# RMS sums inside the last attention pairs, an up matmul among the logits, and router gates spread by 32-row tiles

### What is the reference?

```python
def rmsnorm(x, g):                       # over the 64 channels of a pixel
    n = jnp.sqrt(jnp.sum(x * x, axis=1, keepdims=True))
    return x / jnp.maximum(n, 1e-12) * g[None, :, None, None] * 8.0

# linear attention: context = k v^T per head, out = context q, then w_out
out = jnp.einsum('oc,bchw->bohw', w_out, out) + b_out[None, :, None, None]
x = x + rmsnorm(out, g2)

t = to_tokens(x)                         # (16, 256, 64)
u = (t - mean(t)) / sqrt(var(t) + 1e-5)  # layer norm over the 64 channels
gate = softmax(mean(u, axis=0) @ Wr + br)          # (256 pixels, 8 experts)
h = relu(bn1(einsum('bfd,edh->bfeh', u, W1) + b1))
h = relu(bn2(einsum('bfeh,ehk->bfek', h, W2) + b2))
t = t + einsum('bfed,fe->bfd', einsum('bfeh,ehd->bfed', h, Wo) + bo, gate)
```

### What was edited?

- The sums of squares of quads 0, 1 and 2 are issued on TensorE ahead of, within and behind pair 6 (before: behind turn_round of pair 7, behind its context and behind its context_out). Floors, roots and rescales of these quads, and the centring of quads 0 and 1, are woven into the last two pairs on all three engines. The sums and variances use other PSUM banks.
- The first up matmul, `up0(0)`, stands between the logits of quads 1 and 2 (before: behind all logits).
- `gate0` has 32 columns for each half of the pixels, eight of them filled, and four copies of its transpose are made, one on each group of 32 partitions of `gT`. The eight spreads then use 32 rows each, one group after another, where they used 128 rows each.

```diff
--- before.py
+++ after.py
@@ -51,6 +51,7 @@
 WARM = 2
 LOG_EXP, SIGMOID, GELU = "natural_log_exp_and_others", "sigmoid_and_others", "gelu_and_others"
 GATE_BANKS = (7, 5, 4, 6)
+SUM_BANKS, VAR_BANKS = (0, 1, 0, 6), (1, 0, 7, 6)
 UP_BANKS = (0, 1, 2, 6)
 GATES_LATE = 2
 NT = PAIRS * HALF
@@ -206,7 +207,7 @@
         lg = sb("lg", [P, HALF, E0])
         lgm = sb("lgm", [P, HALF])
         lge = sb("lge", [P, HALF, E0])
-        gate0 = sb("gate0", [P, HALF * E0])
+        gate0 = sb("gate0", [P, HALF, 32])
         gT = sb("gT", [P, NPX])
         sc2d = IK[0:C, 0, 0, 0, 0:E0 * H0].rearrange("r (e n) -> r e n", e=E0)
 
@@ -313,7 +314,7 @@
         @block.gpsimd
         def _(pool):
             nc.gpsimd.memset(XP[:, :, :, :], 0.0).then_inc(g_pad, 1)
-            nc.gpsimd.memset(gT[:, :], 0.0).then_inc(g_pad, 1)
+            nc.gpsimd.memset(gate0[:, :, :], 0.0).then_inc(g_pad, 1)
 
 
             def copy_pair(p, u):
@@ -505,20 +506,39 @@
 
             def square_sums(q):
                 pe.wait_ge(a_zsq, 2 * q + 2)
-                if q >= 2:
-                    pe.wait_ge(v_ru, q - 1)
-                mm(bank(q % 2), w("blockones"), sq[:, q, :], start=True, stop=True).then_inc(p_ss, 1)
-
+                if q == 2:
+                    pe.wait_ge(v_ru, 1)
+                mm(bank(SUM_BANKS[q]), w("blockones"), sq[:, q, :], start=True, stop=True).then_inc(p_ss, 1)
+
+            def centred1(q):
+                pe.wait_ge(v_xa, q + 1)
+                centred(2 + q, q)
+
+            def variance1(q):
+                variance(1, q, q, VAR_BANKS[q])
+
+            pe.wait_ge(a_ek, PAIRS)
+            square_sums(0)
             context(PAIRS - 2, 0)
+            square_sums(1)
             context_out(PAIRS - 2, 0)
             turn_round(PAIRS - 1, 1)
-            square_sums(0)
             output(PAIRS - 2, 0)
+            square_sums(2)
             context(PAIRS - 1, 1)
-            square_sums(1)
+            pe.wait_ge(v_q, PAIRS)
+            pe.wait_ge(a_v, PAIRS)
+            centred1(0)
+            centred1(1)
             context_out(PAIRS - 1, 1)
-            square_sums(2)
             output(PAIRS - 1, 1)
+            variance1(0)
+            square_sums(3)
+            centred1(2)
+            variance1(1)
+            centred1(3)
+            variance1(2)
+            variance1(3)
 
 
             def logits0(q):
@@ -528,25 +548,24 @@
                                   start=(p == 0), stop=(p == PAIRS - 1))
                 return last
 
+            def up0(m):
+
+                q, c = m // CH0, m % CH0
+                pe.wait_ge(v_xn, QUADS + q + 1)
+                if m > 0:
+                    pe.wait_ge(a_h1, 2 * m)
+                for i in range(2):
+                    own = slice(i * C, (i + 1) * C)
+                    mm(bank(i), w("w1")[own, c * P:(c + 1) * P], quad(XN[own, :], q), start=True, stop=True)\
+                        .then_inc(p_w1, 1)
+
             pe.wait_ge(s_w[2], 16)
-            pe.wait_ge(v_xa, 1)
-            centred(2, 0)
-            square_sums(QUADS - 1)
-            pe.wait_ge(v_xa, 2)
-            centred(3, 1)
-            variance(1, 0, 0, 6)
-            pe.wait_ge(v_xa, 3)
-            centred(4, 2)
-            variance(1, 1, 1, 7)
-            pe.wait_ge(v_xa, 4)
-            centred(5, 3)
-            pe.wait_ge(a_ln, QUADS + 1)
-            variance(1, 2, 2, 6)
-            pe.wait_ge(a_ln, QUADS + 2)
-            variance(1, 3, 3, 7)
             for q in range(QUADS):
                 pe.wait_ge(v_xn, QUADS + max(q + 1, 2))
                 last = logits0(q)
+                if q == 1:
+                    pe.wait_ge(a_ln, QUADS + 2)
+                    up0(0)
             last.then_inc(p_f, 1)
 
 
@@ -555,13 +574,16 @@
                 if step == 0:
                     pe.wait_ge(v_f, 1)
                     for j in range(HALF):
-                        last = mm(PS[0:E0, 6, j * P:(j + 1) * P], gate0[:, j * E0:(j + 1) * E0], w("ident"),
-                                  start=True, stop=True)
+                        for n in range(4):
+                            last = mm(PS[n * 32:(n + 1) * 32, 6, j * P:(j + 1) * P], gate0[:, j, :], w("ident"),
+                                      start=True, stop=True)
                 elif step == 1:
                     pe.wait_ge(v_f, 2)
-                    for x in range(E0):
-                        last = mm(PS[:, GATE_BANKS[x // 2], (x % 2) * NPX:(x % 2 + 1) * NPX],
-                                  w("ident")[:, x:x + 1].broadcast_to([P, P]), gT[:, :], start=True, stop=True)
+                    for x in range(2):
+                        for n in range(4):
+                            own, at = slice(n * 32, (n + 1) * 32), n * 32 + 2 * n + x
+                            last = mm(PS[:, GATE_BANKS[n], x * NPX:(x + 1) * NPX],
+                                      w("ident")[own, at:at + 1].broadcast_to([32, P]), gT[own, :], start=True, stop=True)
                 elif step == 2:
                     pe.wait_ge(a_gr, 2)
                     for x in range(E0):
@@ -581,17 +603,6 @@
 
             def variance_of(r):
                 variance(2, r, 0, 7)
-
-            def up0(m):
-
-                q, c = m // CH0, m % CH0
-                pe.wait_ge(v_xn, QUADS + q + 1)
-                if m > 0:
-                    pe.wait_ge(a_h1, 2 * m)
-                for i in range(2):
-                    own = slice(i * C, (i + 1) * C)
-                    mm(bank(i), w("w1")[own, c * P:(c + 1) * P], quad(XN[own, :], q), start=True, stop=True)\
-                        .then_inc(p_w1, 1)
 
             def mid0(m):
 
@@ -676,7 +687,6 @@
                                   stop=(part == 1))
                 last.then_inc(p_ik, 1)
 
-            up0(0)
             gates0(0)
             up0(1)
             gates0(1)
@@ -959,27 +969,34 @@
                     rows_of_k(p + 1, 1 - u)
                     soft_q(p + 2, u)
                     output(p)
-            rows_of_k(PAIRS - 1, 1)
-            output(PAIRS - 2)
-            output(PAIRS - 1)
-
-
             def inverse_norm(q):
                 act.wait_ge(v_ru, q + 1)
                 fn(sq[:, q, :], sq[:, q, :], ACT.Ln).then_inc(a_rln, 1)
                 act.wait_ge(a_rln, q + 1)
                 fn(sq[:, q, :], sq[:, q, :], ACT.Exp, scale=-0.5).then_inc(a_rr, 1)
 
-            for q in range(3):
-                inverse_norm(q)
-            for q in range(QUADS + 1):
-                if q < QUADS:
-                    squares(1, 2 + q, q, q)
-                if q == 0:
-                    inverse_norm(QUADS - 1)
-                if q > 0:
-                    log_of(1, q - 1, q - 1, 6 + (q - 1) % 2, eps[:, 1:2])
-                    inverse_root(1, q - 1, q - 1)
+            def squares1(q):
+                squares(1, 2 + q, q, q)
+
+            def deviation1(q):
+                log_of(1, q, q, VAR_BANKS[q], eps[:, 1:2])
+                inverse_root(1, q, q)
+
+            inverse_norm(0)
+            rows_of_k(PAIRS - 1, 1)
+            inverse_norm(1)
+            output(PAIRS - 2)
+            squares1(0)
+            inverse_norm(2)
+            squares1(1)
+            output(PAIRS - 1)
+            deviation1(0)
+            inverse_norm(3)
+            squares1(2)
+            deviation1(1)
+            squares1(3)
+            deviation1(2)
+            deviation1(3)
 
 
             act.wait_ge(v_lg, 1)
@@ -1264,21 +1281,11 @@
                     sums_of_k(p + 1, 1 - u)
                     transposed(p + 1, 1 - u)
                     max_q(p + 2, u)
-            for p in range(PAIRS - 2, PAIRS):
-                context(p, p % 2)
-                if p + 1 < PAIRS:
-                    soft_q(p + 1, 1)
-                context_out(p, p % 2)
-                if p + 1 < PAIRS:
-                    sums_of_k(p + 1, 1)
-                    transposed(p + 1, 1)
-
-
             rms = Chain(dve, v_rms, QUADS)
 
             def floored(q):
                 dve.wait_ge(p_ss, q + 1)
-                ts(sq[:, q, :], bank(q % 2), NORM_FLOOR ** 2, None, ALU.max).then_inc(v_ru, 1)
+                ts(sq[:, q, :], bank(SUM_BANKS[q]), NORM_FLOOR ** 2, None, ALU.max).then_inc(v_ru, 1)
 
             def rescaled(q):
                 dve.wait_ge(a_z, 2 * q + 2)
@@ -1286,14 +1293,27 @@
                 rms.link(stt(quad(Z, q), quad(Z, q), g28[:, :], sq[:, q, :], ALU.mult, ALU.mult))
                 tt(quad(X, q), quad(X, q), quad(Z, q), ALU.add).then_inc(v_xa, 1)
 
-            for q in range(3):
-                floored(q)
-            for q in range(QUADS):
-                rescaled(q)
-                if q == 0:
-                    floored(QUADS - 1)
-            for q in range(QUADS):
+            def scaled1(q):
                 scaled(1, q, q, 2 + q, lambda q: quad(XN, q))
+
+            floored(0)
+            context(PAIRS - 2, 0)
+            soft_q(PAIRS - 1, 1)
+            floored(1)
+            context_out(PAIRS - 2, 0)
```

(18 more changed lines are left out.)

### What did one profiled run look like?

How to read it: one execution, slowest core, us unless ns; L and a number is a source line. 1 busy time by engine, 2 the same in 40 slices (tenths; PEclk the granted TensorE clock), 3 DMA queues, 4 the chain that set the end, 5 groups by cost and what they waited for, 6 DMA issues and landing times.

```text
span 516.0 us, 8295 instructions
## 1 busy us (share of the span) xinstructions
PE 467.3 (91%) x3032; PEld 215.7 (42%) x3032; DVE 293.7 (57%) x440; ACT 280.3 (54%) x524; POOL 20.9 (4%) x41
## 2 busy tenths in 40 slices
PE   8589988598999988858999999999998999999996
PEld 3356554154333356633444444444343333333331
DVE  3757774533744657973777777668465333333433
ACT  4624652553445336776444444444476767777774
POOL 2100200000010011020000000000000000000000
PEclk9969998877999998998999999999999999999999
DMA  8200000000000000000000000000000000000000
GB/s 301 102 1 2 0 0 0 1 0 1 0 1 2 1 1 0 1 1 1 1 1 1 1 1 1 1 1 2 0 1 0 1 20 2 2 18 1 20 1 21
DMA packets 3070, 6.67 MB, mean 13 GB/s; under 512 B 224, under 2 KB 2400, under 8 KB 2912
## 3 DMA queue, kind: packets, MB, share of 16 engines
q1 hardware_dynamic: 3040, 6.24, 3.3%
HBM read 5.20 MB, written 1.05 MB: 12 GB/s over the span
## 4 chain that ended last, share of the span: by engine, by line
PE 68%; DVE 17%; ACT 7%; issue 6%; POOL 1%; DVEq 1%; ACTq 0%; POOLq 0%
PE PS L780 12%; PE PS L833 12%; PE PS L847 11%; PE PS L675 5%; DVE sq L1424 3%; PE PS L593 3%; PE PS L605 3%; PE PS L758 2%; PE PS L464 2%; PE PS L381 2%; PE PS L622 2%; PE PS L385 2%; DVE HT L1401 2%; DVE dist L1384 2%; PE PS L768 1%
## 5 line engine op out<-in xcount | busy, mean ns | idle before, releaser
L1424 DVE TENSOR_TENSOR sq<-PS,Z 128x1024 f32<-128x1024 f32 x72 | 88.1, 1225 | 39.4 <-PE PS L768 36.0
L1123 ACT ACTIVATE arena<-PS,W 128x512 f32<-128x512 f32 x128 | 77.5, 687 | 32.9 <-PE PS L833 32.8
L780 PE MATMUL PS<-sq,IK 128*64 128x256 f32 x576 | 78.8, 395 | 5.4 <-DVE sq L1424 2.8
L1492 DVE SCALAR_TENSOR_TENSOR arena<-PS,W,arena 128x512 f32<-128x512 f32 x32 | 24.0, 751 | 73.7 <-PE PS L847 70.9
L833 PE MATMUL PS<-XN,W 64*128 64x512 f32 x256 | 64.1, 616 | 0.5 <-ACT arena L1123 0.5
L847 PE MATMUL PS<-arena,W 128*64 128x512 f32 x256 | 62.2, 605 | 0.0
L1084 ACT ACTIVATE Z<-PS 128x512 f32<-128x512 f32 x72 | 42.9, 595 | 29.8 <-PE PS L758 14.9
L780 PEld LDWEIGHTS PS<-sq,IK 128*64 128x64 f32 x576 | 35.8, 137 | 32.8 <-DVE sq L1424 15.0
L1047 ACT ACTIVATE IK<-PS 128x512 f32<-128x512 f32 (+1 forms) x40 | 22.0, 554 | 43.8 <-PE PS L675 43.8
L833 PEld LDWEIGHTS PS<-XN,W 64*128 64x128 f32 x256 | 21.9, 186 | 40.0 <-ACT arena L1123 25.0
L1334 DVE SCALAR_TENSOR_TENSOR arena<-PS,nbi,arena 128x512 f32<-128x512 f32 x32 | 22.6, 746 | 21.7 <-PE PS L605 21.6
(11 more groups left out here) (167 smaller groups left out, 607.9 us busy)
## 6 DMA issues: line engine op xcount, KB each, us to landing
W<-pack SPq DMA_DIRECT2D x1, 1568.0 KB, 11.5
X<-x SPq DMA_DIRECT2D x4, 256.0 KB, 4.3
out<-X SPq DMA_DIRECT2D x4, 256.0 KB, 2.1
W<-pack SPq DMA_DIRECT2D x1, 776.0 KB, 8.4
W<-pack SPq DMA_DIRECT2D x1, 742.0 KB, 6.9
W<-pack SPq DMA_DIRECT2D x1, 419.5 KB, 5.3
s<-sel SPq DMA_DIRECT2D x1, 352.0 KB, 11.7
W<-pack SPq DMA_DIRECT2D x1, 192.0 KB, 2.5
```

Source lines behind the costliest of these rows:

```text
L780: last = mm(PS[i * C:(i + 1) * C, 7, u * NPX:(u + 1) * NPX], IK[:, u, i, h, k * C:(k + 1) * C], M[:, s, i, h, :], start=(k == 0 and h == 0 ...
L1123: fn(H[:, n % 8, :], bank(UP_BANKS[2 * c + i]), ACT.Gelu, bias=w("mb1")[:, 2 * e + c:2 * e + c + 1])\
L1424: tt(M[:, s, :, :, :], PS[:, 2 + 2 * s:4 + 2 * s, :].rearrange("r i (h n) -> r i h n", h=HALF), bc(hx[:, s, :, :], 2, HALF), ALU.mult).the ...
L1492: stt(zw[:, g % 2, :], bank(3 + g % 2), w("mb2")[:, g:g + 1], wrep[:, g % 2, :], ALU.add, ALU.mult)\
```

### How long did it take before?

| what | value |
|---|---|
| median of three runs | 514.93 us |
| the three runs | 514.93, 517.14, 514.66 us |
| profiled execution: its own time | 517.81 us |
| profiled execution: span of the core | 516.0 us |
| mean granted TensorE clock | 0.962 |
| TensorE busy | 467.3 us (91%) |
| VectorE busy | 293.7 us (57%) |
| ScalarE busy | 280.3 us (54%) |
| GpSimd busy | 20.9 us (4%) |

### Faster or slower?

Faster: a run takes 2.8% less time than it did.

The changed kernel took 501.65 us (median of four runs, 500.98 to 502.81) where the kernel before took 515.63 us beside it (514.66 to 517.14): 14.0 us less, a ratio of 0.9719 with a 95% interval of 0.9679 to 0.9759. A second set of six runs of the same kernel had a median of 501.83 us, where before took 518.14 us beside it, a ratio of 0.9669 (0.9630 to 0.9708). The gain was forecast as 9.5 us and measured as 14.0, 4.5 us more.

A forecast was written before the change was run, and what follows sets the result against it. The prediction saw no engine full, but a chain passing from engine to engine. Net 5.5 us to the logits, 3 us behind them and 1 us of half clock made about 9.5 us less: 505.5 us, between 502 and 509.5.

The forecast's parts named there:

- The stretch behind the last output: Last attention output to last router logits: only quad 3's chain (9 us) and logits (5 us) remain, 14 us instead of 22.1.
- 2.5 us back: Last two pairs: two sums of 1.1 us ahead of the last context, and delaying roots and rescales, cost 2.5 us.
- The gates' spread: Between logits and first mid matmul: overlapping 32-row matmuls cut the spread from 5.15 to about 1.5 us, 3.6 less.
- two terms: Logits to first mid matmul: net 3 us from spread and gates' turn, plus 1 us from a shorter half-clock stretch.
- The up matmul among the logits: Counted within the logits' 5 us; the softmax it no longer hides, with more gate-turn matmuls, returns about 0.5 us.
- The rest of the kernel: Behind the first mid matmul: the prediction's sum held no term for this part.

### Why was the prediction right in direction and short in size?

The kernel took 501.65 us, just below the range of 502 to 509.5 us: 14.0 us were gained where 9.5 were forecast. The main cause of the measured 14 us is the weave of the norm's sums, roots and centrings into attention's last two pairs. With the weave alone put back the kernel took 516.33 us (0.9941 of before), against 501.65 and 501.83 with it. Between the last attention output and the last logit 24.1 us stand without the weave and 13.3 with it. With TensorE's idle time filled by matmuls that nobody reads, and the weave still put back, the 24.1 became 19.4 at full clock. So in these traces about 6 us are a shorter chain and about 5 us are half clock that no longer comes. The Trainium skill's page "TensorE: Matmul & The Clock Gate", Part 1, says that the clock's default is throttled and that activity releases it; by that rule, the fillers' effect agrees: granted clock 1.00 from 92 to 104 us with them, 0.50 to 0.84 without.

**The stretch behind the last output was forecast well in its length.** It was to shrink from 22.1 to 14 us, with only the last quad's chain left; it measured 13.3. The reason given was the chain alone. But the 22.1 us had been measured with the clock at 0.70 to 0.87 from 92 to 108 us, and the 14 us were added up from rows at full clock, so what the clock gives back was in the difference without being named.

**The step that failed is "2.5 us back".** The last two pairs were charged with two sums of 1.1 us that now stand ahead of the last context, and with roots and rescales that delay the pair's own steps. But the kernel before has its three sums ahead of the last output too, two of them between the last context and that output. These two were moved within the stretch and not added to it. TensorE's timelines, before and changed:

```profile
81.95 2.08 PE L510 MATMUL PS<-sq,W 128*128 128x512 f32 x2
...
86.92 1.13 PE L510 MATMUL PS<-sq,W 128*128 128x512 f32 x2
...
89.51 1.10 PE L510 MATMUL PS<-sq,W 128*128 128x512 f32 x2 [1.07 <-DVE sq L1281]
```

```profile
85.52 1.12 PE L382 MATMUL PS<-X,W 128*128 128x512 f32 x2
87.49 1.12 PE L382 MATMUL PS<-X,W 128*128 128x512 f32 x2 [0.84 <-DVE X L1294]
```

The changed kernel has its three sums at 75.47, 78.44 and 82.55 us. New on TensorE in these pairs are only the two centrings above, of 1.1 us each, which the forecast did not name. They, the roots and the rescales went in part into waits: in the trace of before VectorE waited up to 4.56 us at a time here, ScalarE 5.47 us and TensorE 1.07 us. At full clock on both sides the two pairs took 14.46 us without the weave and 15.20 with it, so the cost is 0.7 us. What is more, the trace of before had 16.05 us in this place, for its clock was at 0.64 from 80 to 84 us, which the estimate did not count. Between the traces of before and changed the term is 0.85 us of gain, 3.4 us off.

**The gates' spread was forecast by the right mechanism.** It fell from 5.15 us to 1.09, forecast 1.5. That different groups of 32 rows work at once was shown by taking all eight spreads from one group: 3.97 us, as long as with 128 rows (3.95). The Trainium skill's page "TensorEngine Tiling (Array Packing)", Key Properties, says that different tiles can execute matmuls in parallel; these two runs agree with it. Between the logits and the first mid matmul the gain was 5.2 us where 4 were forecast in two terms. With 128 rows put back into the changed kernel the spread took 3.95 us, all but its first 0.5 us at full clock, so at least 1.2 of its 4.1 us are the clock.

**The up matmul among the logits was given no value of its own.** It was counted as work in the sum of the logits and as cover that the softmax loses. Putting it behind the logits again cost 2.7 us in the median, of which the trace shows 2.0 between output and first mid matmul. Of these, 0.7 us are a wait for its activation, which runs early when it stands among the logits; 0.9 us are the spread at half clock (2.09 us), and 0.4 us the up matmul itself, 2.08 us long, outlasting the softmax. That its place among the logits keeps the clock up is not shown: with it there the clock was full to the last logit in four of six traces. In a second trace of the changed kernel it fell at 104.7 us, in the second half of the logits, and without the weave at 108.1 us, behind the first half.

**The rest of the kernel was put at nothing, without a reason.** The trace of before is 1.6 us longer behind the first mid matmul. It has a second dip to half clock, at 236 to 244 us (0.77 and 0.80), that the changed kernel's trace lacks, in code that the change does not touch. The forecast had no reason for it, so as far as the record goes that gain was luck.

**The parts do not add.** Taken away one at a time they cost 14.5 us (weave), 4.9 (gates) and 2.7 (up matmul), 22 in all for a change of 14 to 16. Without the weave the other two together gain 0.6%. One reason is in the traces: without the weave the up matmul among the logits ran at half clock itself (1.94 us).

**What stays open.** Without the weave the ten runs fell into two groups 5 us apart, and only the lower was traced: 511.25 us, 10.3 us above the changed kernel's traced run. The upper group's mean granted clock was 0.948 to 0.955 against 0.968 to 0.971, by which I estimate some 17 us more at half clock; where they lie was not seen. The order of the weave and its other PSUM banks were put back together, so their shares are not separated. And 2.2 us of the cost of the 128-row gates came as half clock at 364 to 372 us, in code that is the same in both kernels. The kernel with filled idle time shows the same dip, the changed kernel does not; why the dip comes was not tried. Last, a filler in the changed kernel was not tried: it still has half clock from 104.6 to 108.0 us, and takes 5.61 us from the logits to the first mid matmul where the kernel with fillers takes 4.46.

### What carries over to other kernels?

Work that is ready early and queues behind the last step of a pipeline belongs into that pipeline's own waits. Price it by what those waits leave over, not by its durations, and first look whether it already stands somewhere in the same stretch. Where TensorE's clock is at half in the stretch that a change shortens, count the clock as a term of its own, by rows at both levels; here it was 4.7 of the 10.8 us that the weave took from the main stretch. Before a small difference is put down to an edit, compare the traces behind the edited code too: here a dip to half clock in unchanged code was worth 1 to 2 us.

### What did the runs show of the hardware that was not expected?

- With the up step behind the logits, the granted clock fell from 1.00 to 0.50 at about 100.7 us while TensorE was 1.00 busy, in a row of 32 logit matmuls of 8 columns. With the up step (two matmuls of 512 columns, 1.06 us) in their middle it was 1.00 until 104.6 us in one trace of the changed kernel, and fell among the logits at 104.7 us in the other.
- With seven matmuls on a tile of zeros, 128 x 512, in TensorE's idle time the clock was 1.00 from 92 to 104 us, where it was 0.50 to 0.84 without them; the median was 8.1 us lower.
- Sixteen passes of 256 columns took 3.97 us from one group of 32 rows and 3.95 us with 128 rows, the first 0.5 us of both at half clock, and 1.16 us from four groups in turn at full clock.
- Two kernels that differ only ahead of 113 us had different clocks 250 us later, in the same code: 0.50 and 1.00 at 368 to 372 us, with 2.2 us between them behind the first mid matmul.
